# Patch matmuls of a vision tower with the image tile stationary and the weights moving

### What does this kernel compute?

```python
tokens = jnp.einsum('bpi,hi->bph', patches, W) + b          # the patch matmuls
tokens = jnp.concatenate([cls, tokens], axis=1)
h = tokens * pos_embed[None, :, :]
h = h + sliding_window_attention(layernorm(h), W_c)
h = h + moe_ffn(layernorm(h), ...)                          # router, top 2 of 16 experts, shared, ff
```

### What was edited?

The image tile, 128 tokens of it, becomes the stationary operand and the weight slice moves, so the sums come out token by feature. A half takes two matmuls of 128 columns per slice in place of one of 256. The bias rides in a row of the weights (`ONE_ROW`) that meets a row of ones in the image buffer, whose gap rows were zero. `hF`, its copy and the `t1` transposes are gone; VectorE multiplies the two banks of a group by the positions in two operations. The patch sums of even and odd groups alternate between two pairs of banks, and the other results share the remaining banks, with a wait of the scores on VectorE's h2.

```diff
-        pa = bank[0]
-        t1, t2, s_ps, t3 = tiles_of(2), bank[3], tiles_of(1), bank[5]
-        c_ps, w_ps, t4, t5 = bank[2], bank[3], tiles_of(4), bank[5]
-        l_ps = bank[6][:, 0:GT * E].rearrange("p (t e) -> p t e", t=GT)
+        pa = [[bank[b][:, 0:HTOK].rearrange("p (u d) -> p u d", u=HALVES) for b in pair] for pair in ((0, 6), (1, 2))]
+        t2, s_ps, t3 = bank[3], tiles_of(4), bank[5]
+        c_ps, w_ps, t4, t5 = bank[5], bank[3], tiles_of(4), bank[3]
+        H2_STEP = 3
+        l_ps = bank[7][:, P:P + GT * E].rearrange("p (t e) -> p t e", t=GT)
...
-            eng.memset(xb[g][2 * 32:FOURTH, b * w:(b + 1) * w], 0.0).then_inc(done, 1)
+            eng.memset(xb[g][2 * 32:FOURTH, b * w:(b + 1) * w], 1.0).then_inc(done, 1)
...
+            act.wait_ge(pads_zeroed, 1)
+            act.dma_start(wlaid[:, ONE_ROW, 0:1], tok_b.unsqueeze(1)).then_inc(bias_laid, 16)
             act.wait_ge(ld_w, 16)
-            act.wait_ge(pads_zeroed, 1)
...
-            def take_patch(g):
-                act.wait_ge(xunit_used, units_before(g, HALVES))
-                act.activation(hF[:, :], pa[:, :], ACT.Identity, bias=col(V_TB)).then_inc(hF_ready, 1)
-
...
-                    dve.wait_ge(t1_done, r + 1)
-                    dve.tensor_tensor(h[k][:, :, :], t1, bc(pos_t[:, :].unsqueeze(1), [P, GT, D]), ALU.mult)\
-                       .then_inc(h_ready, 1)
+                    dve.wait_ge(xunit_used, units_before(r, HALVES))
+                    for t in range(HTOK // P):
+                        ins = dve.tensor_tensor(h[k][:, t:GT:HTOK // P], pa[k][t], bc(pos_t[:, :].unsqueeze(1), [P, HALVES, D]),
+                                                ALU.mult)
+                    ins.then_inc(h_ready, 1)
...
+            pe.wait_ge(bias_laid, 16)
...
+            def patch(g, k, lo, hi):
+
+                if lo == 0 and not (isinstance(g, int) and g < 2):
+                    pe.wait_ge(h_ready, g - 1)
                 for n in range(lo, hi):
...
-                    out_cols = pa[:, u * HTOK:(u + 1) * HTOK]
                     for s in range(4 * i, min(4 * i + 4, MAIN)):
-                        cols_in = xquad[i][:, s % 4 // 2, :, s % 2] if i < QUADS else xlast[:, :]
-                        ins = pe.matmul(out_cols, wp[:, s], cols_in, start=s == 0, stop=s == MAIN - 1)
+                        for t in range(HTOK // P):
+                            own = slice(t * P, (t + 1) * P)
+                            cols_in = xquad[i][:, s % 4 // 2, own, s % 2] if i < QUADS else xlast[:, own]
+                            ins = pe.matmul(pa[k][t][:, u], cols_in, wp[:, s], start=s == 0, stop=s == MAIN - 1)
...
+                pe.wait_ge(dve_step, g * DVE_STEPS + H2_STEP)
...
-                pe.wait_ge(hF_ready, g + 1)
-                transposes(lambda t: t1[:, t], lambda t: hF[:, t * P:(t + 1) * P], GT, t1_done)
```

More of the change, by code:

```diff
@@ L65 @@
 HTOK, HIMG = GTOK // HALVES, GIMG // HALVES
-N_LOADS = 18
+N_LOADS = 17
+ONE_ROW = FOURTH - 1
 C_ID, C_MASK, C_CLS, C_KEEP, C_IOTA, C_PREF, C_BASE, C_TILE = 0, 128, 192, 193, 194, 210, 338, 354
@@ L77 @@
 V_FB2 = V_FB1 + EC
-V_LG, V_LB, V_FG, V_FB, V_TB = V_FB2 + 1, V_FB2 + 2, V_FB2 + 3, V_FB2 + 4, V_FB2 + 5
-V_END = V_TB + 1
+V_LG, V_LB, V_FG, V_FB = V_FB2 + 1, V_FB2 + 2, V_FB2 + 3, V_FB2 + 4
+V_END = V_FB + 1
 def constants():
@@ L203, in build @@
         fm = sb("fm", [P, max(4 * GTOK, TILES * TOPK * E)])
-        xT, aT, cT, hF = (fm[:, i * GTOK:(i + 1) * GTOK] for i in range(4))
+        xT, aT, cT = (fm[:, i * GTOK:(i + 1) * GTOK] for i in range(3))
         th = aT
@@ L282, in build @@
         xact_ready, block_moved, xunit_used = sem("xact_ready"), sem("block_moved"), sem("xunit_used")
-        gap_zeroed_dve, gap_zeroed_pool = sem("gap_zeroed_dve"), sem("gap_zeroed_pool")
-        wp_ready = sem("wp_ready")
+        gap_filled_dve, gap_filled_pool = sem("gap_filled_dve"), sem("gap_filled_pool")
+        wp_ready, bias_laid = sem("wp_ready"), sem("bias_laid")
         x_loaded = [[sem(f"x_loaded{k}{u}") for u in range(HALVES)] for k in range(2)]
-        hF_ready, t1_done, h_ready = sem("hF_ready"), sem("t1_done"), sem("h_ready")
+        h_ready = sem("h_ready")
         var1_ready, rstd1_ready, xh_ready, vp_ready = sem("var1_ready"), sem("rstd1_ready"), sem("xh_ready"), sem("vp_ready")
@@ L359, in block_parts, with fill_gap @@
             return buf[FOURTH:P, :, n * EXTRA:(n + 1) * EXTRA], buf[lo:hi, :, MAIN:PATCH]
-        def zero_gap(eng, g, b, done):
+        def fill_gap(eng, g, b, done):
             w = XCOLS // GIMG
-            eng.memset(xb[g][2 * 32:FOURTH, b * w:(b + 1) * w], 0.0).then_inc(done, 1)
+            eng.memset(xb[g][2 * 32:FOURTH, b * w:(b + 1) * w], 1.0).then_inc(done, 1)
         def units_before(g, u):
@@ L388, in load_x @@
                     if isinstance(g, int) and g < 2:
-                        for eng_zeroed, order in ((gap_zeroed_dve, DVE_GAPS), (gap_zeroed_pool, POOL_GAPS)):
+                        for eng_zeroed, order in ((gap_filled_dve, DVE_GAPS), (gap_filled_pool, POOL_GAPS)):
                             if (g, b) in order:
@@ L532, in _ @@
                      (vecs[V_LB:V_FG], ln_b.unsqueeze(0)), (vecs[V_FG:V_FB], f_g.unsqueeze(0)),
-                     (vecs[V_FB:V_TB], f_b.unsqueeze(0)), (vecs[V_TB:V_END], tok_b.unsqueeze(0)),
+                     (vecs[V_FB:V_END], f_b.unsqueeze(0)),
                      (pos_t[0:SEQ], pos[1:SEQ + 1]), (pos_t[SEQ:P], pos[1:SEQ + 1]),
@@ L641, in body @@
                 route_b(g, nt)
-                if ahead:
-                    take_patch(g + 1)
                 high_next(0, 1)
@@ L649, in _ @@
             copy_units(0, 0, 0, HALVES * UNITS)
-            copy_units(1, 1, 0, 1)
-            take_patch(0)
-            copy_units(1, 1, 1, 4)
+            copy_units(1, 1, 0, 4)
             body(0, 0, 0, nt=1)
@@ L763, in _ @@
             for n in range(8):
-                zero_gap(pool, *POOL_GAPS[n], gap_zeroed_pool)
+                fill_gap(pool, *POOL_GAPS[n], gap_filled_pool)
             pool.wait_ge(wp_t, W_TILES)
-            zero_gap(pool, *POOL_GAPS[8], gap_zeroed_pool)
-            pool.wait_ge(gap_zeroed_pool, len(POOL_GAPS))
+            fill_gap(pool, *POOL_GAPS[8], gap_filled_pool)
+            pool.wait_ge(gap_filled_pool, len(POOL_GAPS))
             def rstd(var_ready, n, dst, var, ready):
@@ L874, in _ @@
             for n in range(3):
-                zero_gap(dve, *DVE_GAPS[n], gap_zeroed_dve)
+                fill_gap(dve, *DVE_GAPS[n], gap_filled_dve)
             dve.memset(wlaid, 0.0).then_inc(pads_zeroed, 1)
@@ L894, in _ @@
                                     wnat[:, c, y:y + rows, MAIN:PATCH]).then_inc(w_laid, 1)
-            zero_gap(dve, *DVE_GAPS[3], gap_zeroed_dve)
-            zero_gap(dve, *DVE_GAPS[4], gap_zeroed_dve)
+            fill_gap(dve, *DVE_GAPS[3], gap_filled_dve)
+            fill_gap(dve, *DVE_GAPS[4], gap_filled_dve)
             dve.wait_ge(w_laid, CH + CH * len(BLOCKS))
-            zero_gap(dve, *DVE_GAPS[5], gap_zeroed_dve)
+            fill_gap(dve, *DVE_GAPS[5], gap_filled_dve)
             for j in range(len(BLOCKS)):
@@ L901, in _ @@
             dve.wait_ge(wp_t, W_TILES)
-            zero_gap(dve, *DVE_GAPS[6], gap_zeroed_dve)
+            fill_gap(dve, *DVE_GAPS[6], gap_filled_dve)
             dve.wait_ge(ld_id, 16)
@@ L1302, in _ @@
                     ins.then_inc(wp_t, 1)
-            def patch(g, lo, hi):
+            def patch(g, k, lo, hi):
+                if lo == 0 and not (isinstance(g, int) and g < 2):
+                    pe.wait_ge(h_ready, g - 1)
                 for n in range(lo, hi):
@@ L1366, in patches @@
                     if ahead:
-                        patch(g + 1, lo, hi)
-                pe.wait_ge(hF_ready, g + 1)
-                transposes(lambda t: t1[:, t], lambda t: hF[:, t * P:(t + 1) * P], GT, t1_done)
+                        patch(g + 1, 1 - k, lo, hi)
                 patches(0, 1)
@@ L1401, in _ @@
             pe.matmul(w_ps[:, 0:P], wc[:, 1], xclsT, start=True, stop=True).then_inc(w_done, 1)
-            patch(0, 0, HALVES * UNITS)
+            patch(0, 0, 0, HALVES * UNITS)
             body(0, 0, 0, nt=1)
```

### Where does the old version spend its time?

One profiled execution on the slowest core, in us unless ns is written; L12 is line 12 of the kernel. 1 busy time (PEld: TensorE's weight loads), 2 busy tenths in 40 slices (PEclk: granted clock), 3 DMA queues, 4 the chain that ended last, 5 costly groups with the idle time before them and its releaser, 6 DMA issues.

```text
span 1035.5 us, 21771 instructions
## 1 busy us (share of the span) xinstructions
PE 905.2 (87%) x5346; PEld 743.5 (72%) x5346; DVE 669.0 (65%) x2129; ACT 581.0 (56%) x1024; POOL 451.8 (44%) x408
## 2 busy tenths in 40 slices
PE   1899999999999999985158999999999758999986
PEld 1677777777777777763158999999999535555554
DVE  8367788777777777764437666666666255665563
ACT  2556666666666666642134565655655435665664
POOL 6012545454544455543721122222122477787860
PEclk9799999999999999995569999999999989999999
DMA  9977777777777777411386888888887223323321
GB/s 237 239 219 220 211 217 215 217 217 215 216 220 218 219 218 219 126 41 41 116 275 199 244 252 247 248 248 245 247 248 234 69 59 86 86 83 88 92 74 34
DMA packets 208007, 186.39 MB, mean 180 GB/s; under 512 B 16909, under 2 KB 182378, under 8 KB 207722
## 3 DMA queue, kind: packets, MB, share of 16 engines
q1 hardware_dynamic: 192400, 156.82, 53.0%
q0 software_dynamic: 12256, 27.81, 8.0%
q10 hardware_dynamic: 3322, 1.44, 0.5%
HBM read 150.15 MB, written 35.85 MB: 180 GB/s over the span
## 4 chain that ended last, share of the span: by engine, by line
PE 55%; issue 14%; POOL 13%; DVE 12%; ACT 2%; DMA 2%; SPq 1%; DVEq 0%; POOLq 0%; ACTq 0%
PE bank L1311 18%; PE bank L1446 14%; PE bank L1435 11%; POOL region L837 10%; POOL rstd L770 3%; PE bank L1316 3%; PE bank L1424 2%; DVE region L872 2%; PE bank L1324 1%; PE bank L1346 1%; DMA region<-y_rows,gidx 1%; DVE region L364 1%; DVE i L1041 1%; PE bank L1332 1%; PE bank L1388 1%
## 5 line engine op out<-in xcount | busy, mean ns | idle before, releaser
L1311 PE MATMUL bank<-xf,wp 128*128 128x256 f32 x1280 | 313.8, 391 | 1.4 <-ACT xf L569 1.4
L1311 PEld LDWEIGHTS bank<-xf,wp 128*128 128x128 f32 x1280 | 234.2, 190 | 43.5 <-ACT xf L569 1.7
L677 ACT ACTIVATE region<-bank,cols 128x256 f32<-128x256 f32 x320 | 135.3, 478 | 119.2 <-PE bank L1435 119.2
L770 POOL TENSOR_TENSOR rstd<-var,neghalf 128x4 f32<-128x4 f32 (+2 forms) x51 | 91.6, 1795 | 247.9 <-DVE var L953 162.1
L569 ACT ACTIVATE xf<-region 128x1024 f32<-128x1024 f32 x160 | 174.1, 1135 | 3.3 <-PE bank L1311 3.3
L786 POOL DMA_INDIRECT z_rows<-z,posg x130 | 150.5, 1158 | 37.6 <-issue 37.6
L815 POOL DMA_DIRECT2D y_rows<-region x80 | 58.1, 726 | 234.2 <-DVE region L1131 225.3
L1446 PE MATMUL bank<-region 128*128 128x128 f32 x1280 | 156.7, 276 | 0.0
L1446 PEld LDWEIGHTS bank<-region 128*128 128x128 f32 x1280 | 151.0, 193 | 0.0
L837 POOL DMA_INDIRECT region<-y_rows,gidx x130 | 130.7, 1005 | 41.1 <-issue 36.9
L1435 PE MATMUL bank<-parts 128*128 128x256 f32 x960 | 136.6, 292 | 3.8 <-DVE parts L1147 2.8
(11 more groups left out here) (173 smaller groups left out, 1174.6 us busy)
## 6 DMA issues: line engine op xcount, KB each, us to landing
region<-in_x SPq DMA_DIRECT2D x384, 196.0 KB
region<-in_L_ffn_ew SPq DMA_DIRECT2D x160, 256.0 KB, 3.4
region<-z_rows SPq DMA_DIRECT2D x80, 128.0 KB, 2.8
y_rows<-region POOLq DMA_DIRECT2D x80, 128.0 KB, 3.1
out<-region SPq DMA_DIRECT2D x65, 64.0 KB
ht_dram<-hT SPq DMA_DIRECT2D x16, 256.0 KB, 3.4
r_dram<-rr SPq DMA_DIRECT2D x16, 256.0 KB, 3.6
region<-ht_dram SPq DMA_DIRECT2D x16, 256.0 KB, 5.5
```

The source lines that it names most:

```text
L677: act.activation(ehT[n % 2][:, c], bank[1 + c][:, 0:EROWS], ACT.Silu, bias=bias[c])\
L770: pool.tensor_tensor(dst, var, neghalf[:, 0:var.shape[1]], ALU.pow).then_inc(ready, 1)
L1311: ins = pe.matmul(out_cols, wp[:, s], cols_in, start=s == 0, stop=s == MAIN - 1)
```

### How long did it take before?

| | |
|---|---|
| median of three runs | 1039.3 us (1036.5 to 1039.92) |
| profiled execution, time / span | 1037.23 us / 1035.5 us |
| busy: TensorE, VectorE, ScalarE, GpSimd | 87%, 65%, 56%, 44% of the span |
| patch matmuls (L1311), all forms, 104 to 414 us | 234.6 us of TensorE's 298.8 us busy |
| one group of the steady stretch | 27.3 us (xh transposes start at 304.96 and, five groups on, at 441.27) |
| idle of TensorE before the router's matmul, 104 to 414 us | 7.5 us, released by ScalarE's hT |

### Faster or slower?

About level: a run takes 0.33% more time than it did.

The changed kernel takes 1040.45 us (median of 29 runs, 1037.96 to 1043.38) against 1037.06 us for the kernel before on the same chips (29 runs). The ratio is 1.0033, with a 95% interval of 1.0025 to 1.0041: the change makes the kernel slower by about 3.4 us. The profiled execution took 1039.44 us, with a span of 1037.7 us.

The account below looks back on a forecast made before the run. TensorE's queue and VectorE's chain from router logits to xh were taken to close each 27.3 us group together. Gains of 0.1 to 0.2 us over 15 groups (1.5 to 3 us) plus about 2 us once gave 1035 us, range 1028 to 1042.

Parts of the forecast that it names:

- a pair of 128-column matmuls costs 0.445 us: Patch stage: two 128-column matmuls, priced from the scores' 0.89/4 = 0.22 us each, replace one 256-column matmul of 0.455 us.
- The 0.455 us on the other side: Patch stage, kernel before: price of one 256-column matmul, taken as 1.82/4 from a unit of four.
- the 21 of the forecast: Of 42 matmul pairs a group, those counted between xh and the router's matmul, each gaining 0.01 us.
- 0.2 us less were expected: From xh to the router's matmul: 21 pairs, each 0.01 us cheaper, gain 0.2 us a group.
- the doubled loads hide: Patch matmuls cut in two: twice the weight loads stay hidden, as the scores' fresh loads suggested.
- The danger named for the other side: Doubled every-second-word loads don't hide: 15% on 19 us of patches a group, 1082 us; slower by over 0.3%: 0.17.
- the four transposes' 0.43 us mostly doesn't reach the end: TensorE, each group: removed transposes save 0.43 us, but h can hardly start earlier, so TensorE waits at the xh transposes.
- h in two operations costs 0.13 us more: VectorE's h: two operations of 256 instead of one of 512 add about 0.13 us, estimated from 0.69 us.
- about 2 us come once at both ends: Before the first group and in the last: dropped copy, transposes and handovers save about 2 us together.

### Why was the prediction wrong?

The forecast was 4 to 5 us faster, from the 1039.3 us of three runs to 1035 us, in a range of 1028 to 1042. The kernel came out 3.4 us slower, 1040.45 us against the 1037.06 us that 29 runs of the kernel before gave. That 1040.45 us lies in the range is no merit of the reasoning: the sign was wrong.

The main cause: the patch matmuls became dearer by 3%, where they had been expected to become cheaper by 2%. Four slices of 256 tokens take 1.88 us with the image tile stationary, against 1.82 us before. What the forecast left out is how the image words lie. ScalarE lays them in pairs of slices, so a tile of one slice is every second word. With the changed kernel's tiles taken dense and all else alike, the four slices took 1.79 us, a group 27.21 instead of 27.71 us, and the kernel 1031.8 us, 0.44% less than the kernel before instead of 0.33% more. The kernel before pays for the step too: with its moving columns taken dense, its four slices took 1.73 us in place of 1.82. So the change didn't bring the step in, it moved it to the stationary side. Cutting the matmuls in two with the image still moving left the four slices at 1.82 us, so with these words the 0.06 us came with the exchange of the operands. Between dense words the changed form costs 0.06 us more than the old one too (1.79 against 1.73 us).

- **That a pair of 128-column matmuls costs 0.445 us.** This is the step that failed. It was priced from the scores, at 0.22 us a matmul, whose stationary operand lies dense. The patch tiles don't, and a pair cost 0.47 us. The changed kernel itself shows the dense price: its last slice, from a dense buffer, took 0.44 us a pair. The 0.455 us on the other side was a price with every second word, so a dense row was held against a strided one. The dense price of one matmul of 256 columns stood in the trace of the kernel before, in the last slice of each half:

```profile
309.98 0.59 PE L1311 MATMUL bank<-xlast,wp 128*128 128x256 f32 x2
310.41 3.79 PE L1311 MATMUL bank<-xf,wp 128*128 128x256 f32 x16
```

That is 0.43 us. Dense against dense, the pair's 0.445 us is 3% dearer and not 2% cheaper, and 3% is what the strided forms then differed by. That the two agree may be luck: between dense words most of the 3% comes with the cut, between strided ones it comes with the exchange of the operands. Between the xh transposes and the router's matmul lie six units of four slices and one last slice, 25 pairs and not the 21 of the forecast. At 0.06 to 0.07 us a unit they make 0.4 us, and that part of the group grew from 15.27 to 15.68 us where 0.2 us less were expected. Over 15 groups that is about 6 us, the whole loss and more.

- **That the doubled loads hide.** This held for dense loads under a strided moving operand. With the kernel before only cut into 128-column matmuls, which doubles loads and matmuls and leaves the image moving, four slices took 1.82 us as before and the kernel 1.0004 of before (0.9993 to 1.0015). Its last slice, where the image lies dense, took 0.443 us cut against 0.43 us uncut. The danger named for the other side, loads of every second word that don't hide, was the right place, but priced at 15% of the patch time and 1082 us. It came at 3%.

- **That the four transposes' 0.43 us mostly doesn't reach the end.** This was right. The part from the router's matmul to the next xh transposes went from 12.06 to 12.03 us. With four transposes put back into the changed kernel it grew by 0.18 us only, and the kernel by about 3 us. In the changed kernel TensorE stood idle before the xh transposes in five of the groups, for 0.38 to 0.64 us, waiting for VectorE. With its tiles taken dense it waited there in every group between 104 and 414 us, and the part was still 12.02 us. With the kernel before given dense columns it was 11.99 us. So VectorE's chain left under 0.1 us to gain there. The same bound fits with the dearer units in this part not lengthening it: four units at 0.06 to 0.07 us are less than the 0.43 us of the transposes that went.

- **That h in two operations costs 0.13 us more.** It cost 0.07 us (0.76 against 0.69 us).

- **That about 2 us come once at both ends.** The dropped copy, transposes and handovers gave about that much. At the start, the time from the first group's last slice to the next patch matmuls fell from 1.86 to 0.45 us. In the last group, the part from the router's matmul to the xh transposes fell from 10.91 to 9.98 us. But two costs stood against it that the forecast didn't have. The weight transposes now wait for the bias to land in the weight buffer and began at 15.27 instead of 14.48 us, and the first patch matmul came 0.80 us later with them (32.42 against 31.62). The first group's own patch matmuls took another 0.80 us more, up to its last slice. So the first xh transposes came 0.26 us later than before (60.40 against 60.14). The kernel was not tried without that load of the bias.

The Trainium skill, in "SBUF — State Buffer", section "Door 1: The DMA port swizzle", says of SBUF reads that consecutive accesses to one 16-byte line run at full bandwidth with at least two hits per line, "so how far you can stride for free depends on dtype: 4 fp32". Every second float32 word makes two hits a line and would be free by that rule. The measurement differs: 1.88 against 1.79 us on the stationary side, and 1.82 against 1.73 us on the moving side. Why those reads are slower inside the chip, no run here shows.

### What carries over to other kernels?

Price a matmul from a row whose operands lie in memory as yours will, not only from one of the same shape, and when you compare two forms, take both prices from rows that lie alike: a dense price held against a strided one turned a loss of 3% into a gain of 2% here. When two engines reach a meeting point at the same time, work taken off one of them turns into its wait there, while a cost added on the stretch where it alone sets the pace counts in full. So cut the loop at the meeting points and add up each part by itself.

### What did the runs show of the hardware?

What four slices of 256 tokens in float32 cost on TensorE, at the granted clock of 1.00:

| matmuls | image operand | us | where |
|---|---|---|---|
| 4 of 256 columns | moving, every second word | 1.82 | kernel before |
| 4 of 256 columns | moving, dense | 1.73 | kernel before, dense |
| 8 of 128 columns | moving, every second word | 1.82 | kernel before, cut in two |
| 8 of 128 columns | stationary, every second word | 1.88 | changed kernel |
| 8 of 128 columns | stationary, dense | 1.79 | changed kernel, dense |

And one slice of 256 tokens from the dense last-slice buffer, the mean of 16 or 17 in each trace:

| matmuls | image operand | us | where |
|---|---|---|---|
| 1 of 256 columns | moving, dense | 0.430 | kernel before |
| 2 of 128 columns | moving, dense | 0.443 | kernel before, cut in two |
| 2 of 128 columns | stationary, dense | 0.446 | changed kernel |

A step of two words costs 0.09 us, about 5%, on either side. Cutting the matmuls in two costs nothing while every second word moves, but between the dense forms 8 matmuls take 0.06 us more than 4, and the last slices show most of that in the cut itself: 4 x 0.013 = 0.05 us. So the prices don't add up. The slower stream seems to cover the other, which is an inference from these numbers and wasn't isolated further. The largest unexpected thing is that the kernel before had 5.6 us to gain from a dense layout alone (1031.20 against 1036.79 us), which a profile that shows TensorE busy for 298.8 of 310 us doesn't tell. What ScalarE would pay to write that layout was not tried.
